# Norms and routing of a group cut into pieces around each tile's reciprocal, with the routing one group later

### What is the reference?

```python
def _L0_xattn_ref(q, k, v, Wq, bq, Wk, bk, Wv, bv, Wo, bo, gamma, beta):   # 16 heads, d 64, 77 keys
    scores = jnp.einsum('bhqd,bhkd->bhqk', qh, kh)
    probs = jax.nn.softmax(scores, axis=-1)
    attn = jnp.einsum('bhqk,bhkd->bhqd', probs, vh)
    out = attn.transpose(0, 2, 1, 3).reshape(B, Sq, N_HEAD * D_V) @ Wo + bo
    x = q + out
    return gamma * (x - mean(x)) * jax.lax.rsqrt(var(x) + 1e-3) + beta

def _L0_ffn_ref(x, Wg, W1, W2, W3, Ws1, Ws2, Ws3):        # E 32 experts, TOP_K 4, D 256, H 128
    scores = jax.nn.softmax(xf @ Wg, axis=-1)
    weights, indices = jax.lax.top_k(scores, TOP_K)
    C = CAP_FACTOR * P // E                               # P = T * TOP_K pairs, T = 4096 tokens
    for e in range(E):
        pos = jnp.nonzero(pair_expert == e, size=C, fill_value=P)[0]
        ...
        out = swiglu(xg, W1[e], W2[e], W3[e]) * w[:, None]
        y = y.at[tok].add(out)
    return (y + swiglu(xf, Ws1, Ws2, Ws3)).reshape(B, S, D)

x = x + _L0_xattn_ref(_layernorm(x), ctx_1024, ctx_1024, ...)     # x: (4, 1024, 256), float32
x = x + _L0_ffn_ref(_layernorm(x), ...)
```

### What does the change do?

The group work is cut into smaller functions, which lie on either side of the reciprocal of a tile on VectorE. The rows are normalised at t = 3 in place of 2, the row transposes and the gate logits move from t = 3 of the next group to t = 0 of the one after, the choice moves to t = 1, its counts to t = 2, the slots to t = 0 of the third group, and the scatter to t = 1 and 2 of that group. `ago(j, p, d)` is the group d groups back. The buffers `rows` and `slot` stay two deep.

```diff
@@ -302,12 +302,12 @@
 
             return n % size
 
-        def phase1(eng, step):
-
-            for g in range(2):
+        def phase1(eng, step, first=1):
+
+            for g in range(2 * first):
                 for t in range(TG):
-                    step(0, g, t)
-            with eng.Fori(1, NG // 2) as j:
+                    step(g // 2, g % 2, t)
+            with eng.Fori(first, NG // 2) as j:
                 for p in range(2):
                     for t in range(TG):
                         step(j, p, t)
...
@@ -315,7 +315,7 @@
         def drain(step, first, last):
 
             for n in range(first, last + 1):
-                step(NG // 2, n // TG, n % TG)
+                step(NG // 2 + n // (2 * TG), n // TG % 2, n % TG)
 
         def turns(eng, stages, order, load_turn=None):
 
...
@@ -613,7 +613,7 @@
             pool.affine_select(out=upto[:, :, :], in_=upto[:, :, :], compare_op=ALU.is_ge, fill=0.0, base=0,
                                pattern=[[1, E], [-1, E]], channel_multiplier=0).then_inc(s["upto_ready"], 1)
             pool.wait_ge(s["ld_bc"], 32)
-            slots_due = counter(pool, "slot_ready", 1, 1)
+            slots_due = counter(pool, "slot_ready", 2, 1)
 
             def step(j, p, t):
                 if live(j, p):
...
@@ -629,22 +629,22 @@
                     pool.tensor_tensor(xres[:, ph, :, :], xres[:, ph, :, :],
                                        beta_b[:, :].unsqueeze(1).to_broadcast([P, TG, D]), ALU.add
                                        ).then_inc(s["xb_ready"], 1)
-                if t >= 2 and live(*ago(j, p, 2)):
-
-                    jh, ph = ago(j, p, 2)
-                    if t == 2:
+                if t in (1, 2) and live(*ago(j, p, 3)):
+
+                    jh, ph = ago(j, p, 3)
+                    if t == 1:
                         wait(pool, "rows_ready", (num(jh, ph) + 1) * TG)
                         wait(pool, "rows_of_y_ready", num(jh, ph) + 1)
                         wait(pool, "weights_ready", num(jh, ph) + 1)
                         slots_due(num(jh, ph) + 1)
-                    for tt in ((0, 1) if t == 2 else (2, 3)):
+                    for tt in ((0, 1) if t == 1 else (2, 3)):
                         for k in range(TOPK):
                             pool.indirect_dma_start(
                                 out=lists, out_offset=bass.IndirectOffsetOnAxis(ap=slot[:, ph, tt, k:k + 1], axis=0),
                                 in_=rows[:, ph, tt, :], in_offset=None).then_inc(lists_ready[ph], 16)
 
-            phase1(pool, step)
-            drain(step, 0, 2 * TG - 1)
+            phase1(pool, step, 2)
+            drain(step, 0, 2 * TG + 2)
 
 
             pool.wait_ge(s["zeroed"], 16 * NT)
...
@@ -741,17 +741,17 @@
             def step(j, p, t):
                 jh, ph = ago(j, p, 1)
                 j2, p2 = ago(j, p, 2)
-                if t == 1 and live(j2, p2):
+                if t == 3 and live(j2, p2):
                     wait(act, "slot_e_ready", num(j2, p2))
                     wait(act, "prefix_psum", num(j2, p2) + 1)
                     nc.scalar.activation(pos[:, :, :].rearrange("p t e -> p (t e)"), m_ps[:, 0:TG * E], ACT.Copy
                                          ).then_inc(s["pos_sbuf"], 1)
-                if t == 3 and live(jh, ph):
-                    move_xn2T(jh, ph, 0)
+                if t == 0 and live(j2, p2):
+                    move_xn2T(j2, p2, 0)
                 jn, pn, tn = tile_ago(j, p, t, -1)
                 if live(j, p) and live(jn, pn):
                     move_xnT(jn, pn, tn)
-                if t == 0 and live(j2, p2):
+                if t == 1 and live(j2, p2):
                     wait(act, "lshifted", num(j2, p2) + 1)
                     nc.scalar.activation(lexp[:, :, :], lexp[:, :, :], ACT.Exp).then_inc(s["lexped"], 1)
                 if live(j, p):
...
@@ -766,8 +766,8 @@
                                                     bias=nmax[:, t % 2, h:h + 1], accum_out=ssum[:, t % 2, h:h + 1])
                         if h % HB == HB - 1 or h == NH - 1:
                             last.then_inc(s["exped"], 1)
-                if t == 3 and live(jh, ph):
-                    move_xn2T(jh, ph, 1)
+                if t == 0 and live(j2, p2):
+                    move_xn2T(j2, p2, 1)
                 jm, pm, tm = tile_ago(j, p, t, 1)
                 if live(jm, pm):
 
...
@@ -781,12 +781,12 @@
                 jx, px, tx = tile_ago(j, p, t, -2)
                 if live(jx, px):
                     norm_x(jx, px, tx)
-                if t == 3 and live(jh, ph):
-                    wait(act, "lshifted", num(jh, ph))
-                    wait(act, "logits_psum", num(jh, ph) + 1)
+                if t == 0 and live(j2, p2):
+                    wait(act, "lshifted", num(j2, p2))
+                    wait(act, "logits_psum", num(j2, p2) + 1)
                     nc.scalar.activation(logits[:, :, :].rearrange("p t e -> p (t e)"), m_ps[:, 0:TG * E], ACT.Copy
                                          ).then_inc(s["logits_sbuf"], 1)
-                if t == 2 and live(jh, ph):
+                if t == 3 and live(jh, ph):
 
                     for tt in range(TG):
                         wait(act, lists_ready[ph], jh * (16 * TG * TOPK))
...
@@ -807,9 +807,9 @@
             act.wait_ge(s["pt_psum"], NT * 3)
             shared_silu(0, 0)
             shared_silu(0, 1)
-            drain(step, 2, TG)
+            drain(step, 2, TG + 1)
             shared_silu(1, 0)
-            drain(step, TG + 1, 2 * TG - 1)
+            drain(step, TG + 2, 2 * TG - 1)
             shared_silu(1, 1)
             for g in range(2, MID):
                 for c in range(KC):
...
@@ -927,10 +927,10 @@
             nc.vector.memset(sm[:, :, HK:HKP], 0.0).then_inc(s["pad_ready"], 1)
 
 
-            res_stats_due = counter(dve, "res_stats", 2 * TG, TG)
-            x2_stats_due = counter(dve, "x2_stats", 2 * TG, TG)
-            probs_due = counter(dve, "prob_ready", 1, 1)
-            tops_due = counter(dve, "top_ready", TG, TG)
+            res_stats_due = counter(dve, "res_stats", 4 * TG, TG)
+            x2_stats_due = counter(dve, "x2_stats", 4 * TG, TG)
+            probs_due = counter(dve, "prob_ready", 3, 1)
+            tops_due = counter(dve, "top_ready", 3 * TG, TG)
 
             def second_norm(jh, ph):
 
...
@@ -943,9 +943,14 @@
                     wait(dve, "x2_ready", (g - 1) * TG + (t + 1))
                     nc.vector.scalar_tensor_tensor(scaled[:, t, :], res[:, t, :], mv2[:, t, 0:1], gamma_b[:, :],
                                                    ALU.subtract, ALU.mult).then_inc(s["scaled_ready"], 1)
+
+            def second_scale(jh, ph):
+
+                g = num(jh, ph)
+                wait(dve, "mv2_ready", (g + 1) * TG)
                 rsqrt(dve, "ln2_step", g * RSQRT_OPS, mv2[:, :, 1], EPS_ATT, nw2)
 
-            def third_norm(jh, ph):
+            def residual(jh, ph):
 
                 g = num(jh, ph)
                 wait(dve, "xb_ready", g + 1)
...
@@ -956,12 +961,20 @@
                     wait(dve, "rows_ready", (g - 1) * TG)
                     nc.vector.scalar_tensor_tensor(x2[:, ph, t, :], scaled[:, t, :], nw2[:, 2, t:t + 1],
                                                    xres[:, ph, t, :], ALU.mult, ALU.add).then_inc(s["x2_ready"], 1)
+
+            def third_norm(jh, ph):
+
+                g = num(jh, ph)
                 for t in range(TG):
                     wait(dve, "x2_ready", g * TG + (t + 1))
                     nc.vector.bn_stats(st3[:, t, :], x2[:, ph, t, :]).then_inc(s["x2_stats"], 1)
                 x2_stats_due((g + 1) * TG)
                 for t in range(TG):
                     nc.vector.bn_aggr(mv3[:, t, :], st3[:, t, :]).then_inc(s["mv3_ready"], 1)
+
+            def third_scale(jh, ph):
+
+                g = num(jh, ph)
                 wait(dve, "rows_ready", g * TG)
                 wait(dve, "mv3_ready", (g + 1) * TG)
                 rsqrt(dve, "ln3_step", g * RSQRT_OPS, mv3[:, :, 1], EPS_LN, nw3)
...
@@ -998,6 +1011,10 @@
                 tops_due((g + 1) * TG)
                 for t in range(TG):
                     nc.vector.max_index(topi[:, t, :], top[:, t, :], prob[:, t, :]).then_inc(s["topi_ready"], 1)
+
+            def mark(jh, ph):
+
+                g = num(jh, ph)
                 wait(dve, "topi_ready", (g + 1) * TG)
                 nc.vector.tensor_copy(topf[:, :, :], topi[:, :, 0:TOPK]).then_inc(s["topf_ready"], 1)
                 wait(dve, "topf_ready", g + 1)
...
@@ -1010,18 +1027,22 @@
                     nc.vector.tensor_reduce(mask[:, :, :], onehot[:, :, :, :].rearrange("p t k e -> p t e k"), AX,
                                             ALU.add).then_inc(s["mask_ready"], 1)
                 wait(dve, "mask_ready", g + 1)
+                wait(dve, "prefix_psum", g)
                 nc.vector.tensor_reduce(gsum[:, :], mask[:, :, :].rearrange("p t e -> p e t"), AX, ALU.add
```

(75 more changed lines are left out.)

### What does the profiler show before the change?

One profiled execution on the slowest core, in us unless ns is written; L12 is line 12 of the kernel. 1 busy time (PEld: TensorE's weight loads), 2 busy tenths in 40 slices (PEclk: granted clock), 3 DMA queues, 4 the chain that ended last, 5 costly groups with the idle time before them and its releaser, 6 DMA issues.

```text
span 911.5 us, 17213 instructions
## 1 busy us (share of the span) xinstructions
PE 771.0 (85%) x3710; PEld 579.1 (64%) x3711; DVE 542.7 (60%) x1656; ACT 408.6 (45%) x1673; POOL 378.2 (41%) x352
## 2 busy tenths in 40 slices
PE   6767999999898989898588678888989898989880
PEld 5555677767676767676444367777767676766440
DVE  1873245949595958596756135555555555654568
ACT  3445867776767676767031013333333333333100
POOL 1001222255555556464854214545554545454000
PEclk9988999999999999999879879999999999999995
DMA  6345132244443534794395775656554545452996
GB/s 233 115 126 178 65 110 102 85 161 140 138 164 125 174 118 165 250 331 141 128 374 203 258 255 174 211 175 205 183 179 148 166 146 168 149 164 74 336 359 226
DMA packets 132859, 164.20 MB, mean 180 GB/s; under 512 B 11253, under 2 KB 120771, under 8 KB 132803
## 3 DMA queue, kind: packets, MB, share of 16 engines
q1 hardware_dynamic: 118979, 121.66, 42.2%
q0 software_dynamic: 13824, 41.96, 13.1%
HBM read 84.77 MB, written 78.81 MB: 179 GB/s over the span
## 4 chain that ended last, share of the span: by engine, by line
PE 59%; DVE 19%; issue 8%; ACT 6%; DMA 4%; SPq 3%; DVEq 1%; ACTq 0%
PE psum L1461 16%; PE psum L1235 10%; PE psum L1315 8%; PE psum L1475 8%; PE psum L1357 7%; PE psum L1399 5%; ACT sm L765 3%; DVE big L1213 3%; PE psum L1410 2%; DVE ln1g L920 2%; DVE x L957 2%; PE psum L1378 2%; DMA big<-in_x 2%; SPq L519 2%; ACT rows L794 1%
## 5 line engine op out<-in xcount | busy, mean ns | idle before, releaser
L656 POOL DMA_INDIRECT y_d<-sm,yrow x160 | 155.4, 971 | 176.5 <-DVE yrow L1183 154.2
L1461 PE MATMUL psum<-big,xbT 128*128 x640 | 168.5, 386 | 1.5 <-DVE eh L1190 1.3
L765 ACT ACTIVATE sm<-psum,nmax 128x77 f32<-128x77 f32 x512 | 157.4, 365 | 16.8 <-DVE nmax L1070 16.8
L1357 PE MATMUL psum<-big,pT 128*128 (+1 forms) x640 | 149.3, 390 | 2.1 <-DVE res L1085 2.1
L642 POOL DMA_INDIRECT expert_lists<-rows,slot x128 | 126.7, 990 | 54.6 <-issue 38.4
L1315 PE MATMUL psum<-big,xnT 128*128 (+2 forms) x384 | 140.3, 515 | 3.6 <-ACT sm L765 3.0
L623 POOL TENSOR_TENSOR sm<-sm,sinv 128x1232 f32<-128x1232 f32 x32 | 72.1, 2254 | 160.4 <-DVE sinv L1094 160.1
L1357 PEld LDWEIGHTS psum<-big,pT 128*128 128x128 f32 x640 | 123.3, 197 | 18.7 <-DVE res L1085 2.2
L765 ACT ACTIVATION_READ_ACCUMULATOR sm<-psum,nmax 128x1 f32 x512 | 126.8, 248 | 0.0
L825 ACT ACTIVATE eg<-psum 128x128 f32<-128x128 f32 x160 | 44.5, 278 | 165.5 <-PE psum L1461 165.5
L1461 PEld LDWEIGHTS psum<-big,xbT 128*128 128x128 f32 x640 | 110.1, 192 | 13.0 <-issue 2.3
(11 more groups left out here) (179 smaller groups left out, 983.5 us busy)
## 6 DMA issues: line engine op xcount, KB each, us to landing
xblk<-expert_lists SPq DMA_DIRECT2D x160, 160.0 KB, 2.2
y_d<-zero SPq DMA_DIRECT2D x32, 512.0 KB, 4.0
big<-y_d SPq DMA_DIRECT2D x32, 512.0 KB, 8.7
big<-in_L_ffn_W SPq DMA_DIRECT2D x16, 320.0 KB, 6.2
expert_lists<-filler SPq DMA_DIRECT2D x32, 160.0 KB, 2.7
xin<-in_x SPq DMA_DIRECT2D x36, 128.0 KB, 2.1
big<-in_x SPq DMA_DIRECT2D x8, 512.0 KB, 3.3
xres<-in_x SPq DMA_DIRECT2D x8, 512.0 KB, 5.3
```

Of the source, the lines that this page charges most:

```text
L656: pool.indirect_dma_start(out=y_d, out_offset=bass.IndirectOffsetOnAxis(ap=yrow[:, q:q + 1], axis=0), in_=eo[:, q, :], in_offset=None).the ...
L765: last = nc.scalar.activation(sm[:, t % 2, h * SK:(h + 1) * SK], head_scores(h, h + 1), ACT.Exp, bias=nmax[:, t % 2, h:h + 1], accum_out=s ...
L1357: last = mm(o_ps[:, 0:D], pT[:, to % 2, c, :], VO[:, bass.ds(batch(jo, po), 1), c, :], start=c == 0, stop=c == CK - 1)
L1461: last = mm(bank(2 + q % 2)[:, 0:2 * H], xbT[:, q % 2, k, :], ew[:, bass.ds(e, 1), k * 2 * H:(k + 1) * 2 * H], start=k == 0, stop=k == KC - 1)
```

### How long did it take before?

| | |
|---|---|
| time, median of 3 runs | 913.55 us (913.07 to 920.99) |
| the profiled execution's own time | 913.32 us |
| its span | 911.5 us |
| busy: PE / DVE / ACT / POOL | 85% / 60% / 45% / 41% |
| granted TensorE clock, mean | 0.956 |
| PE busy in 196 to 244, 244 to 291, 291 to 337.5, 337.5 to 386 us | 44.26, 44.00, 42.83, 44.61 us |
| granted clock in the same stretches | 0.96, 1.00, 1.00, 0.96 |
| start of the block loop on PE (first transpose) | 532.7 us |

### What happened to the run time?

New time over old: 1.0231, so slower.

The kernel after takes 935.01 us (median of 10 runs, 934.11 to 938.37), the kernel before 913.97 us beside it: 1.0231 times as long, 95% interval 1.0209 to 1.0253. The profiled execution has a span of 931.7 us, against 911.5 us.

A forecast was written before the change was run, and what follows sets the result against it. The prediction took TensorE to bound the first phase and summed 913.5 - 7 (groups two and three) + 2.5 (loop) + 5 (drain) = 914 us, 8 times in 10 between 896 and 926 us.

The forecast's parts named there:

- Where the work was bound: First phase: TensorE bounds the kernel, busy 43 to 44 of some 47 us per group of four tiles.
- The new tie: Loop: rows wait for the scatter two groups before; first rows at 38 us, TensorE wants them at 34.
- the sum for the loop: Loop: 7 us gained in groups two and three, later gains eaten by new waits, 2.5 us added.
- The first term: Loop, groups two and three: only these keep the gain of about 3.4 us per group, 7 us.
- The gain of 3.4 us a group: Loop: waits for late normalised rows and for probabilities go away, about 3.4 us per group.
- The second term: Loop from the fourth group on: new wait of about 4 us per group eats the gain; 2.5 us added.
- the slower clock: Loop: low clock after the longer gap may cost 2 or 3 us.
- The drain: After the loop: third norm's root and bias behind shared gates, label and slots ahead of the table; 5 us added.
- the fill addresses: Drain: made at 486.3 us before, they come about 5 us later, with all behind them.
- The rival: Loop: scatters land in time, 3.4 us back in each of seven groups, near 895 us; over 1% faster: 0.25.

### Why the prediction missed

The forecast was 914 us, no real change, with a range of 896 to 926 us; the kernel took 935.01 us, 1.0231 times the 913.97 us of before.

**The main cause of the slowdown** is one tie: the normalised rows of a group lie in one of two buffers, ScalarE may write them only when the scatter of the group two before has landed, and the change moved that scatter into the same group as the writing, at tiles 1 and 2 with the rows at tile 3. TensorE then stood for 5.45, 4.99, 4.71, 8.36 and 8.96 us, 32.5 us in five groups. With the scatter moved one tile earlier and nothing else, no wait for a scatter was left, and the kernel took 901.75 us, 0.9863 times the kernel before (0.9809 to 0.9917). With half of it moved a tile later the waits were 62.1 us in all and the kernel took 960.85 us, in one run.

**Where the work was bound** was read rightly: TensorE bounds the loop, and what stopped it before was the rows (12.4 us in five groups) and the probabilities (3.0 us). Without any wait for a scatter a group took 42.68 us after the change, against 44.6 us for the same group before.

**The new tie was named ahead, with its times.** The prediction set the last scatter at 35 us after the scores of tile 1 and its landing at 37, the first rows at 38 and TensorE's demand at 34. In the group from 308.88 us the scatter ended at 36.0 and had landed by 37.6; TensorE was ready at 34.0 and got the rows at 38.7.

**The step that failed is the sum for the loop.** It had two terms: 7 us gained in groups two and three, and in the groups behind them a new wait of about 4 us each that eats a gain of some 3.4, with 2 or 3 us for the clock. So the loop was to come out 4.5 us shorter up to the scores of tile 1 of the last group. It came out 14.4 us longer.

The first term was 2.7 us and not 7. The gain of 3.4 us a group was taken from later groups, and it is all three waits read there (17.0 us in five groups); the two that were to go come to 15.4, or 3.1 a group. In the two early groups TensorE had waited far less on the rows before the change:

```profile
145.92 0.66 PE L1235 MATMUL psum<-ident,rows 128*128 128x128 f32 x4 [0.49 <-ACT rows L794]
...
190.53 0.66 PE L1235 MATMUL psum<-ident,rows 128*128 128x128 f32 x4 [1.61 <-ACT rows L794]
```

The second term, put at 2.5 us, was 17.1 us in the four groups from 206.63 to 411.78 us (205.15 against 188.09 us). The sum had taken the new waits and the gain as equal; by its own figures of 4 and 3.4 us they differ by 2.4 us in four groups. What was measured:

- The waits on the rows were 23.5 us where 4 x 4 = 16 us had been counted. More than half of the error is one wait, 8.36 us: GpSimd was done at 395.73 us, but the rows could be written only at 400.93 us, 5.2 us later, where the group before needed 1.5. The DMA share between these moments was 1.07, against 0.33 in the group before. Expert weights of 256 to 640 KB each are loaded just there, as they were before the change, when nothing waited for a scatter. With half of the scatter a tile later it ended behind these loads, at a DMA share of 0.27, and had landed 1.6 us later. That the loads hold up the scatter's data fits all of these; no run took the loads away.
- A wait that had not been counted: TensorE also waits for ScalarE's copies of the transposed rows, 3.0 us here and 0.8 before. After two of the four waits on the rows ScalarE began its copy only after 2.9 and 3.0 us which the profile calls issue; why is not shown.
- The waits on the rows and the probabilities that were to go were 10.0 and 3.0 us in these groups, and they went. With the copies all waits were 26.5 us, against 13.8 before: 12.7 us more.
- The remaining 4.4 us are the slower clock, put at 2 or 3: TensorE's busy time for the same matmuls rose from 174.2 to 178.7 us. The windows of the trace show it around one wait:

```profile
core 0: us, PE busy (x) PEld busy (x) DVE busy (x) ACT busy (x) POOL busy (x), PEclk, DMA share, GB/s
291.30:298.90 7.60, 2.61 (x9) 1.19 (x8) 5.79 (x10) 1.26 (x4) 5.94 (x5) 1.00 0.57 194
298.90:306.00 7.10, 7.10 (x30) 6.12 (x31) 0.15 (x1) 6.59 (x36) 0.00 (x0) 0.76 0.00 0
306.00:309.00 3.00, 3.00 (x29) 3.00 (x28) 0.85 (x3) 2.33 (x5) 2.03 (x1) 1.00 0.38 157
```

TensorE stands for 5 us in the first line, and in the 7 us behind it the granted clock is 0.76, a mixture of the two levels of 1.2 and 2.4 GHz. The granted clock was 0.93, 0.93, 0.97 and 0.93 in the four groups after the change, and 0.96, 1.00, 1.00 and 0.96 before, where the longest wait was 2.5 us. The Trainium skill, page TensorE: Matmul & The Clock Gate, section HAM oscillation — how this bites in real kernels, describes a kernel in which TensorE waits for data between pieces of work, is throttled, and starts the next piece cold. The trace agrees for the wait of 5 us. Short waits are not free of it either: with the scatter a tile earlier the granted clock was 0.76 in the 7 us behind a wait of 1.1 us on the copies (249.88 to 257.00 us).

**The drain** was forecast to cost about 5 us, and cost 6.6 between the last residual and the block loop. In the last group of the loop ahead of it, the wait of 8.96 us took the place of 7.3 us of shorter waits, and with the clock that stretch grew by only 0.6 us. The forecast had the last reciprocal root of the third norm behind the first two gates of the shared expert, and the last rows 3.5 us later by it. TensorE got the last rows 4.6 us later, counted from the last residual. Its wait for them, in the kernel before, after, and after with this root put back ahead of the gates:

```profile
466.49 0.63 PE L1235 MATMUL psum<-ident,rows 128*128 128x128 f32 x4 [1.75 <-ACT rows L794]
...
486.06 1.09 PE L1268 MATMUL psum<-ident,rows 128*128 128x128 f32 x4 [4.80 <-ACT rows L794]
...
485.69 0.63 PE L1268 MATMUL psum<-ident,rows 128*128 128x128 f32 x4 [1.58 <-ACT rows L794]
```

From the last residual to the last counts these three took 31.3, 37.1 and 33.6 us. The rest is seen in the timeline of VectorE after, where the marks of the group before (which experts each of its rows goes to, from 466.92 us) now stand between the statistics of the last residual and their aggregate:

```profile
466.57 0.43 DVE L1114 BATCH_NORM_STATS2 st<-res 128x6 f32<-128x256 f32 x1
466.92 0.16 DVE L1019 CAST topf<-topi 128x16 f32<-128x16 uint32 x1
...
469.43 0.37 DVE L940 BATCH_NORM_AGGREGATE mv<-st 128x2 f32<-128x6 f32 x4
...
484.56 0.16 DVE L982 SCALAR_TENSOR_TENSOR nmr<-mv,nw 128x4 f32<-128x4 f32 x1
...
509.00 0.24 DVE L1168 TENSOR_TENSOR fill_at<-count,region 128x32 int32<-128x32 f32 x1
```

2.9 us pass from the start of the statistics to that of the aggregate, against 0.5 before (451.55 to 452.01 us): the marks cost 2.4 us which the forecast had left out. Counted from the last residual, the last bias comes 7.1 us later than before, and the fill addresses come 7.7 us later, where 5 had been expected. Moving the root forward together with the earlier scatter gave 901.65 us, against 901.75 us without it, so of the slowdown the drain's order is the small part.

**The rival was right in kind.** The prediction named as the way to the faster side that scatters land in time, near 895 us, with 3.4 us back in each of seven groups and 5 us paid in the drain. That is what the earlier scatter brings about: 901.75 us. It gave 2.5 us in each of the four groups (44.5 against 47.0 us), and from the last residual to the block loop 7.7 us were paid.

### What carries over to other kernels?

When work is moved a stage later, count the buffers between its producer and its last reader again. Before the change the last scatter out of a buffer was over 21.6 us before the rows were written into it again:

```profile
400.10 0.97 POOL L642 DMA_INDIRECT expert_lists<-rows,slot  x1 [0.30 <-issue]
...
422.69 2.06 ACT L794 ACTIVATE rows<-x,nmr,nw 128x256 f32<-128x256 f32 x4
```

After it this became the longest chain of the loop, and it hid a gain of 1.4% behind a loss of 2.3%. A forecast wait that is about as long as the gain it eats is not neutral: the slower clock behind it comes on top, and where other transfers ran the wait was 8.4 us in place of 4.7. Before work is put later in a queue, ask whether it can move forward instead; sixteen scatters a group, one tile earlier, were worth 33 us.

### What was not expected of the hardware?

The time from the end of a scatter on GpSimd to the rows that wait for it was 1.5 us where the DMA share between the two was 0.33, and 5.2 us where it was 1.07 and weights were loading. ScalarE showed 2.9 and 3.0 us of issue before its first copy of the transposed rows in every second of the four groups, and 0.2 us of idle time or none in the others. The loop over pairs of groups begins there, so its branch is a possible cause, which no run tested.
